# Four edits to the last expert layer: group scores, written-out loops, deferred row copies, filling rows on GpSimd

## The edit

- In the router of the last layer 32 instructions that each sort one group of eight become nine operations over all 32 groups: the largest, where it stands, how often, the largest of the rest, and their sum.
- In the ranking of all three expert layers, one comparison and one multiply for each batch become one for all batches of a turn.
- ScalarE copies the second half of a turn's rows one turn later, behind the first part of the attention after it.
- Of the 64 blocks of filling rows in the last layer, GpSimd writes 24 by indirect DMA after its last scatter; the sync queue keeps 40.
- ScalarE's and VectorE's loops over the turns of the products are written out in straight code (in the layers with 3 and 10 turns), and so is GpSimd's scatter loop. TensorE's and the sync engine's loops stay.

```diff
     def __init__(self, core, arena, tag, group):
-        super().__init__(core, arena, tag, 64, 24, 1, group)
+        super().__init__(core, arena, tag, 64, 29, 1, group)
         self.bias, self.reset8 = arena.take(64), arena.take(self.group * 8)
         self.groups = arena.take(self.group * 8 * 2)
         self.mask = self.eq
...
-        for i in range(self.group * 8):
-            ins = nc.vector.max(top[:, i, :], v8(choice)[:, i, :])
-        c.link(ins)
-        c.link(nc.vector.tensor_tensor(gs, top[:, :, 0], top[:, :, 1], ALU.add))
+        n8 = self.group * 8
+        first, second, times, other = (self.top[:, i * n8:(i + 1) * n8] for i in range(4, 8))
+        at_first, rest = self.gt, self.cum
+        c.link(nc.vector.tensor_reduce(first, v8(choice), X, ALU.max))
+        c.link(nc.vector.tensor_tensor(v8(at_first), v8(choice), first.unsqueeze(2).to_broadcast([P, n8, 8]), ALU.is_equal))
+        nc.vector.tensor_reduce(times, v8(at_first), X, ALU.add)
+        c.link(nc.vector.scalar_tensor_tensor(rest, at_first, -BELOW, choice, ALU.mult, ALU.add))
+        c.link(nc.vector.tensor_scalar(other, times, 1.5, -BELOW, ALU.is_lt, ALU.mult))
+        nc.vector.tensor_reduce(second, v8(rest), X, ALU.max)
+        c.link(nc.vector.tensor_tensor(other, other, first, ALU.add))
+        c.link(nc.vector.tensor_tensor(second, second, other, ALU.max))
+        c.link(nc.vector.tensor_tensor(gs, first, second, ALU.add))
         self.hold()
         for b in range(self.group):
             ins = nc.vector.max(top[:, b, :], b8(gs)[:, b, :])
...
+    BY_POOL = experts * 3 // 8 if experts > 8 else 0
     HALF = group // 2
...
+            filler_in, filled = core.sem(f"{tag}_filler_in"), core.sem(f"{tag}_filled")
+            fill_index = arena.take(BY_POOL).bitcast(U32)
+            filler = arena.take(ROW)
         lnc = over("lnc", 3, GR)
...
+        def run_out(step):
+
+            step(0, 0, first=True)
+            for g in range(LOOPS - 1):
+                for u in range(1, UNITS + 1):
+                    step(g, u)
+            for u in range(1, UNITS):
+                step(LOOPS - 1, u, last=True)
+
         def load(s):
             if before:
...
+            if BY_POOL:
+                s.dma_start(filler, d[f"{tag}_pad"]).then_inc(filler_in, 16)
...
-            with s.Fori(0, experts // 8) as e:
+            with s.Fori(0, (experts - BY_POOL) // 8) as e:
                 for i in range(8):
...
                     s.dma_start(sorted_x[ds(at, P), :], d[f"{tag}_pad"]).then_inc(pads_in, 16)
             for i in range(2):
                 s.wait_ge(sc[i].sem, sc[i].at(GR, 0))
-            s.wait_ge(pads_in, 16 * (experts + 1))
+            s.wait_ge(pads_in, 16 * (experts - BY_POOL + 1))
+            if BY_POOL:
+                s.wait_ge(filled, 16 * BY_POOL)
             s.wait_ge(tabled.sem, tabled.at(0, 1))
...
             scatter_x(GR - 1)
+            if BY_POOL:
+                p.wait_ge(padded.sem, padded.at(0, 1))
+                p.wait_ge(filler_in, 16)
+                hold()
+                for e in range(BY_POOL):
+                    nc.gpsimd.indirect_dma_start(
+                        out=sorted_x, out_offset=bass.IndirectOffsetOnAxis(ap=fill_index[:, e:e + 1], axis=0),
+                        in_=filler, in_offset=None).then_inc(filled, 16)
...
             if LOOPS > 1:
-                with p.Fori(1, LOOPS) as g:
+                for g in range(1, LOOPS):
...
-            def stage_rows(g, first_of_all=False):
-
-                for i in range(2):
+            def stage_rows(g, first_of_all=False, halves=(0, 1)):
+
+                for i in halves:
                     a.wait_ge(nd.sem, nd.at(g, (i + 1) * HALF))
                     if not first_of_all:
                         a.wait_ge(sc[i].sem, sc[i].at(g, 0))
                         xn[:, i * HALF * P:(i + 1) * HALF * P].rearrange("p (b d) -> p b d", d=P).unsqueeze(2)
                         .to_broadcast([P, HALF, top_k, P]), ACT.Copy).then_inc(xl[i].sem, 1)
-            def turn(g, first_of_all=False, last=False):
-                if before and not last:
+            def turn(g):
+                score(g)
+                answer(g)
+                stage_rows(g, first_of_all=isinstance(g, int) and g == 0)
+
+            def turn_both(g, last=False):
+                if not last:
                     first["act_parts"][0](a, g + 1)
+                if not (isinstance(g, int) and g == 0):
+                    stage_rows(g - 1, first_of_all=isinstance(g, int) and g == 1, halves=(1,))
                 score(g)
-                if before and not last:
+                if not last:
                     first["act_parts"][1](a, g + 1)
                 answer(g)
-                stage_rows(g, first_of_all)
+                stage_rows(g, first_of_all=isinstance(g, int) and g == 0, halves=(0,))
             if before:
                 for part in first["act_parts"]:
                     part(a, 0)
-            turn(0, first_of_all=True)
-            for g in range(1, GR - 1):
-                turn(g)
-            turn(GR - 1, last=True)
+                turn_both(0)
+                turn_both(1)
+                for g in range(2, GR - 1):
+                    turn_both(g)
+                turn_both(GR - 1, last=True)
+                stage_rows(GR - 1, halves=(1,))
+            else:
+                turn(0)
+                for g in range(1, GR):
+                    turn(g)
             if shared:
                 for g in range(G):
...
             silu(0, 0)
-            run(a, step)
+            run_out(step)
             weigh_y(LOOPS - 1, quads - 1)
...
                     place[:, ds(g * (group * top_k), group * top_k)].rearrange("p (b k) -> p b k", k=top_k), best3, 1.0, None,
                     ALU.subtract))
-                for b in range(group):
-                    ins = nc.vector.tensor_tensor(
-                        found4[:, b], key[:, b * experts:(b + 1) * experts].unsqueeze(1).to_broadcast(pairs[:1] + pairs[2:]),
-                        best3[:, b, :].unsqueeze(2).to_broadcast(pairs[:1] + pairs[2:]), ALU.is_equal)
-                c.link(ins)
-                for b in range(group):
-                    ins = nc.vector.tensor_tensor(
-                        found4[:, b], found4[:, b],
-                        router.comb[:, b * experts:(b + 1) * experts].unsqueeze(1).to_broadcast(pairs[:1] + pairs[2:]),
-                        ALU.mult)
-                c.link(ins)
+                c.link(nc.vector.tensor_tensor(found4, be(key).unsqueeze(2).to_broadcast(pairs),
+                                               best3.unsqueeze(3).to_broadcast(pairs), ALU.is_equal))
+                c.link(nc.vector.tensor_tensor(found4, found4, be(router.comb).unsqueeze(2).to_broadcast(pairs), ALU.mult))
                 c.close()
                 nc.vector.tensor_reduce(
                     tail[:, ds(g * (group * top_k * 2), group * top_k * 2)].rearrange("p (n c) -> p n c", c=2)[:, :, 1],
...
             link = order.link
+            if BY_POOL:
+                nc.vector.tensor_scalar(fill_index, carry[:, experts - BY_POOL:], tile_id[:, 0:1], -1.0, ALU.add, ALU.add)
...
             hidden(0, 0)
-            run(v, step)
+            run_out(step)
```

More of the change, by code:

```diff
@@ L34 @@
 MAGIC = 1.5 * 2.0 ** 23
+BELOW = 1.0e38
 CREDIT = 129
@@ L1747, in dve @@
         top, gs, gsel = v8(self.top), self.groups[:, 0:self.group * 8], self.groups[:, self.group * 8:]
-        self.hold()
-        for i in range(self.group * 8):
-            ins = nc.vector.max(top[:, i, :], v8(choice)[:, i, :])
-        c.link(ins)
-        c.link(nc.vector.tensor_tensor(gs, top[:, :, 0], top[:, :, 1], ALU.add))
+        n8 = self.group * 8
[10 more added lines that the diff above has]
+        c.link(nc.vector.tensor_tensor(gs, first, second, ALU.add))
         self.hold()
```

## What the kernel has to compute

```python
x = x + attention(layernorm(x), ctx)             # L3_xattn
t = layernorm(x).reshape(4096, 128)
scores = sigmoid(t @ gate_w.T)
choice = scores + gate_bias
grp = choice.reshape(T, 8, 8)                    # 8 groups of 8 experts
group_scores = sum(top_k(grp, 2)[0], axis=-1)    # the best two of each group
emask = the experts of the 4 best groups
topk_idx = top_k(where(emask, choice, 0), 8)[1]
w = scores[topk_idx]; w = 2.5 * w / (sum(w) + 1e-20)
y_e = (silu(t @ Wg[e].T) * (t @ Wu[e].T)) @ Wd[e].T
x = x + sum over e of w_e * y_e + shared(t)
```

## Baseline

| | us |
|---|---|
| median of 3 runs | 3400.09 |
| lowest and highest | 3382.08 and 3409.85 |
| the profiled execution's own time | 3395.37 |
| its span in the profile | 3393.5 |
| TensorE matmul busy | 2242.8 (66%) |
| VectorE busy | 1747.8 (52%) |
| ScalarE busy | 1091.0 (32%) |
| GpSimd busy | 961.4 (28%) |

### Its profile

How to read it: one execution, slowest core, us unless ns; L and a number is a source line. 1 busy time by engine, 2 the same in 40 slices (tenths; PEclk the granted TensorE clock), 3 DMA queues, 4 the chain that set the end, 5 groups by cost and what they waited for, 6 DMA issues and landing times.

```text
span 3393.5 us, 74104 instructions
## 1 busy us (share of the span) xinstructions
PE 2242.8 (66%) x25288; PEld 1805.9 (53%) x25289; DVE 1747.8 (52%) x4405; ACT 1091.0 (32%) x2141; POOL 961.4 (28%) x1140
## 2 busy tenths in 40 slices
PE   4998788888835855999999559422221356666670
PEld 3665587788823643777777446211111236556660
DVE  3666577777853335788888534444455221111125
ACT  2333377777721322222222113121111013233230
POOL 1111200000053442000000133234555515555551
PEclk9999789998957985999999669655555677777775
DMA  1000000000031220000000320200112222222225
GB/s 72 1 0 20 7 15 14 14 15 14 14 113 37 62 74 13 1 0 0 0 0 0 115 51 28 100 25 29 37 36 74 58 66 73 71 74 71 73 53 223
DMA packets 123058, 147.91 MB, mean 44 GB/s; under 512 B 27199, under 2 KB 103547, under 8 KB 121147
## 3 DMA queue, kind: packets, MB, share of 16 engines
q1 hardware_dynamic: 97779, 98.63, 10.1%
q0 software_dynamic: 25088, 46.59, 4.2%
HBM read 90.24 MB, written 59.36 MB: 44 GB/s over the span
## 4 chain that ended last, share of the span: by engine, by line
PE 40%; DVE 22%; issue 18%; another core or an unknown queue 8%; ACT 5%; SPq 3%; DVEq 2%; POOL 1%; DMA 1%; ACTq 0%; POOLq 0%
PE psum L2153 4%; PE psum L2173 3%; DVE scratch L1274 3%; PE psum L819 3%; PE psum L837 3%; PE psum L1374 2%; PE psum L2147 2%; PE psum L1368 2%; PE psum L1395 2%; ACT scratch L926 2%; SPq L1950 2%; DVE scratch L2492 1%; PE psum L2127 1%; PE psum L427 1%
## 5 line engine op out<-in xcount | busy, mean ns | idle before, releaser
L2469 DVE COPY scratch<-psum 88x512 f32<-88x512 f32 (+2 forms) x156 | 107.3, 688 | 570.2 <-remote 282.6
L2000 POOL DMA_INDIRECT m_sorted_x<-scratch x352 | 341.3, 970 | 127.8 <-issue 110.3
L926 ACT ACTIVATE scratch<-psum 128x1024 bf16<-128x1024 f32 x320 | 322.5, 1051 | 25.9 <-PE psum L819 25.1
L2023 POOL DMA_INDIRECT m_y<-xnT,scratch x224 | 220.4, 984 | 366.3 <-ACT xnT L2265 304.7
L2153 PE MATMUL psum<-scratch,xnT 128*128 x784 | 224.1, 441 | 93.8 <-issue 64.8
L819 PE MATMUL psum<-scratch 128*128 128x128 bf16 x2560 | 211.2, 229 | 66.3 <-ACT scratch L926 48.4
L2173 PE MATMUL psum<-scratch 88*128 (+2 forms) x1248 | 195.7, 307 | 80.0 <-ACT scratch L2265 41.5
L2023 POOL DMA_INDIRECT m_y<-scratch x200 | 196.8, 984 | 178.0 <-ACT scratch L2265 120.0
L837 PE MATMUL psum<-scratch 128*128 128x32 bf16 x7680 | 245.5, 178 | 0.1
L837 PEld LDWEIGHTS psum<-scratch 128*128 128x128 bf16 x7680 | 231.1, 97 | 0.2 <-ACT scratch L926 0.2
L2153 PEld LDWEIGHTS psum<-scratch,xnT 128*128 128x128 f32 x784 | 163.5, 248 | 123.5 <-issue 114.8
(11 more groups left out here) (350 smaller groups left out, 5208.9 us busy)
## 6 DMA issues: line engine op xcount, KB each, us to landing
scratch<-m_sorted_x SPq DMA_DIRECT2D x432, 65.0 KB, 1.8
scratch<-m_y SPq DMA_DIRECT2D x16, 1024.0 KB, 5.9
scratch<-in_m_up SPq DMA_DIRECT2D x1, 5808.0 KB
m_sorted_x<-scratch POOLq DMA_INDIRECT x352
m_sorted_x<-in_m_pad SPq DMA_DIRECT2D x83, 65.0 KB
scratch<-scratch SPq DMA_DIRECT2D x32, 168.0 KB, 2.5
scratch<-in_ctx SPq DMA_DIRECT2D x2, 2048.0 KB, 11.5
scratch<-m_y SPq DMA_DIRECT2D x16, 256.0 KB, 2.8
```

The lines of the kernel that those rows point to most:

```text
L926: nc.scalar.activation(oh[n % 4], places_at[n % 2], ACT.Relu).then_inc(rla.sem, 1)
L2000: nc.gpsimd.indirect_dma_start(out=sorted_x, out_offset=bass.IndirectOffsetOnAxis(ap=index[i][:, n:n + 1], axis=0), in_=staged[i][:, n * R ...
L2023: nc.gpsimd.indirect_dma_start(out=y_rows, out_offset=bass.IndirectOffsetOnAxis(ap=y_index[q][:, i:i + 1], axis=0), in_=ys[q % RING][:, i ...
L2469: nc.vector.tensor_copy(hTs[u % 2][0:rows], bank[6 + u % 2][0:rows, :]).then_inc(hc.sem, 1)
```

## Timing with the edit

The kernel now needs 1.6% less time.

| | before | after |
|---|---|---|
| median, 10 runs each | 3395.04 us | 3343.26 us |
| ratio, 95% interval | | 0.9836 (0.981 to 0.9861) |
| the profiled execution's span | 3393.5 us | 3339.0 us |

A forecast was written before the change was run, and what follows sets the result against it. It took GpSimd's 5.1 us a quad as the product loop's floor and a two-turn ring as the routing's limit: 3400 - 75 (loops) - 50 (routing) - 15 (filling rows) - 5 (rank) = 3255 us, 8 in 10 between 3150 and 3365.

The forecast's parts named there:

- The loops: Last layer's product loop: writing out ScalarE's and VectorE's loops removes VectorE's unnamed waits, read as instruction supply; 75 us less.
- The cap of the loop: Last layer's product loop, 550 us: GpSimd needs 5.1 us a quad, 410 us in all, so at most 140 us can go.
- half: Last layer's product loop: TensorE, still looped, keeps its own issue gaps, so half was counted, 75 us.
- The routing: Last layer's routing turns: nine operations for the sorts and ScalarE's deferred copies save 8 or 9 us a turn, 50 us.
- the forecast's step from VectorE's saving to the turn: Last layer's routing: the scatter, copy, normalise, route ring spans two turns, so VectorE's 7 us goes once per two turns.
- The 10 us that I gave to ScalarE's row copies: Last layer's routing: attention work no longer behind ScalarE's wait for scatters; some 10 us per two turns.
- The filling rows: Last layer, before the product loop: 40 blocks on the sync queue end about 40 us sooner; shared products then limit, 15 us.
- The merged rank operations: Ranking in all three expert layers, one operation for all batches: 5 us less.
- The other side: Product loop: written-out code, fetched under scatter traffic, stalls some 2 us more a quad, 160 us; over 1% slower 0.06.

## Review

### Why the prediction was right and wrong

The direction was right and the size was not: 145 us were forecast and 52 came.

**The main cause of the gain: fewer VectorE instructions in the routing of the last layer, at a time when each costs about 0.5 us (16.5 us for 32 sorts).** With the nine operations in place of 32 sorts a turn and the merged rank operations alone, the kernel took 3326.87 us beside 3378.55, a ratio of 0.9824; the whole change has 0.9836. In the first and the last routing turn the 32 sorts take 2.5 us, in the six turns between them, beside GpSimd's scatters, 10 to 20 us, and the nine operations 2.9 to 4.4. The two parts of this edit were not run apart; the change of the group scores is the larger by the trace, since it takes 12.6 us off each of the six turns, and the merged rank operations take 0.4 us off a turn (4.6 us for the two, where the eight of before took 5.0).

**The loops (75 us forecast, 11.4 in the loop; 7 us with the loops written out alone, 0.9971).** This is the step that failed and most of the miss. I read VectorE's 282.6 us of unnamed waits as the supply of instructions to looped code. With the loops written out they are 292.0 us in the whole change, and 242.4 us in the kernel with the loops written out alone. The evidence that I took for it was confounded: the middle layer has no such waits and no loop, but it also has only four scatters in a row where the last layer mostly has eight. With half of the last layer's scatters left out, and TensorE and the sync engine looped as before, the waits fell to 14.3 us and the loop from 528 to 350 us (TensorE's granted clock was 0.97 of full speed there, 0.76 in the kernel after, and 97 of the 178 us are its faster products). With GpSimd given more other work than the missing scatters had been, there were no such waits and the loop took 480 us. So the waits come with the mass of GpSimd's indirect DMAs, which the change leaves as it is. In the kernel before each of the 34 ended with the semaphore increment of a product of TensorE, 1.6 to 7.2 us after the product's recorded end: beside long runs of scatters the increments, or the products themselves, were late. Why stays open. The Trainium skill, page "Runtime: NRT & Kernel Launch", section "Instruction fetch mechanics", says that a taken branch stalls the engine for a fetch if its target is outside the window of instructions that it holds. Here the trace shows no instruction packet at all between 2825 and 3287 us of the kernel before, which is most of its loop, so those turns fetched nothing and by that rule stalled for nothing. The kernel after has 15 such packets from 2826 to 3260 us, one every 29 us, with no time lost that can be seen.

**The cap of the loop (140 us at most, from GpSimd's 5.1 us a quad).** As a bound on GpSimd's own pace this stood, but nothing showed that GpSimd was what the loop would fall back on. Counting "half" of such a gap is not an estimate if what fills the gap is not known.

**The routing (50 us forecast, 44.2 measured).** That the sum was nearly right is luck, made of wrong parts. I had the sorts at 10.9 us a turn, from busy time plus the idle time that the group of rows lists. The mean over eight turns hides that two of them take 2.5 us, and the wait of up to 4.8 us that stands before the next instruction belongs to it as well: in the six turns that matter the stretch takes 16.5 us on average, and 12.6 us of it go (nine operations take 3.9). That is 75.5 us in six turns, of which the routing kept 44: the forecast's step from VectorE's saving to the turn, by which half of it counts, was nearer to what came than its price of the sorts. Where the other 31 us went is open. The 10 us that I gave to ScalarE's row copies, put off by a turn, are not there: with them alone the ratio is 0.998 (0.9959 to 1.0002), and ScalarE's wait for scatters (195.5 to 108.3 us) came back as a wait for TensorE (42.7 to 137.4 us). ScalarE's 215.4 us of idle time were a wait off the path. VectorE's routing operations are on it: shortened alone, they took the routing from 390.1 to 343.7 us.

**The filling rows (15 us forecast, 2 us lost).** I took the sync engine's 1.9 us for a block of filling rows and GpSimd's 0.98 us a scatter as independent. With 24 blocks moved, GpSimd's run of scatters is 24 longer, the sync engine needs 3.1 us a block beside it, and VectorE's additions of the shared products wait 22.1 and 21.3 us each. The kernel with all blocks back on the sync engine stands at 0.9854 (0.9829 to 0.9879), the whole change at 0.9836 (0.981 to 0.9861): the same within the intervals.

**The merged rank operations (5 us).** Up to the end of the first routing turn of the last layer, with the routing of both earlier layers behind it, the two traces differ by 0.4 us, so in those layers they are worth nothing that can be seen. In the last layer the two operations are 0.4 us a turn shorter.

**The other side (3415 us if written-out code stalls).** Nothing of it came: with the loops written out alone the kernel took 3371.55 us beside 3378.55.

### What to carry to other kernels

Before a wait is explained, look for the same instructions at another time of the same trace: 32 sorts that take 2.5 us in one turn and 20 us in another say at once that something beside them is the cause, and then what else differs is to be found. Where GpSimd issues long runs of indirect DMAs, as here, count the instructions of the others on the critical path, not their elements: here nine wide operations beat 32 narrow ones, though undisturbed they take 2.9 us against 2.5. And moving work to GpSimd as more such DMAs lengthened the stretch in which the sync engine and the shared products were slow. A wait without a name is worth a look at the semaphore events: here they named TensorE's product, recorded as done, whose increment had not come.

### What the runs showed of the hardware

- While GpSimd issues indirect DMAs of 128 rows back to back (one every 1.28 us), some of the other engines' instructions come in steps of about 0.7 us or a multiple: VectorE's sorts start at 2257.28, 2257.98, 2258.70, 2260.10 and 2260.81 us, and in the loop of the kernel before 49 of TensorE's 1922 sequencer instructions and 200 of the sync engine's 1689 take 0.70 us, where register instructions mostly take 0.02 to 0.07 us.
- Semaphore increments come late there, against the recorded ends. VectorE's last sort ended at 2270.19 and its increment came at 2274.27 us; TensorE's increments for the copy came 1.6 to 7.2 us after the product's recorded end in 34 cases of the loop, and at most 0.7 us after it in the middle layer, with four scatters in a row.
- It does not begin with the first scatter. TensorE's slow instructions stand beside the sixth to eighth scatter of a run or just behind it (in other kernels of this case from the fourth on), the sync engine's mostly from the second or third on, and the sorts of the last routing turn, during the third to fifth scatter of a run, still take 2.5 us.
- What the engines share there is open. The Trainium skill, page "DMA: Bandwidth & Descriptors", section "SWDGE vs HWDGE vs iDMA", says that GpSimd's software builds these DMAs' descriptors and writes them into rings in SBUF; no run here tells those writes from the packets of the DMAs themselves, or from the recording of the profile. The last can't be the whole: the profiled execution of the kernel before took 3395.37 us, within the 3382.08 to 3409.85 of its timed runs, unless those are recorded in the same way.
- The two experiments with half of the scatters were run once each, and their routing, with code that is that of the kernel after, took 321.0 and 319.7 us in place of 345.9. That difference is not explained; the product loop's 178 us are far outside it.
